# The node groups' output product on GpSimd, with the batch-norm rows formed ahead of the output transpose

## The chip, the cores and the metric

The kernel runs on one core of a Trainium2 chip. The metric is the device time of one execution in microseconds (us). The kernel before took 6279.27 us in the median of three runs (6274.27 to 6293.22).

## The reference

The reference is a chain of four graph layers over 100,000 nodes with 128 features and 25,000 edges, each with a residual and a layer norm behind it:

```python
x = _layernorm(x + L0(x, edges, edge_attr))   # message passing: two MLPs and a layer norm of its own
x = _layernorm(x + L1(x, edges))              # SAGE: relu(mean(h[src]) @ W_l + b + h @ W_r), twice
x = _layernorm(x + L2(x, edges, edge_weight)) # GCN with self loops, twice
x = _layernorm(x + L3(x, edges))              # attention over edges
# in L3:
mean, var = jnp.mean(x, axis=0), jnp.var(x, axis=0)
xn = (x - mean) * rsqrt(var + BN_EPS) * gamma + beta
e = leaky_relu(tanh(sum(xn @ k1 * xn))[src] + tanh(sum(xn @ k2 * xn))[dst])
out = relu(segment_sum(softmax_over_src(e) * (xn @ kernel)[dst], src))
```

Most nodes have no incoming edge, so for them every layer depends on the node's own row alone. The column means and variances of layer 3 run over all nodes.

## The kernel before

All 100,000 nodes are treated as if they had no edges, in 196 groups of 512 (`dense_stream`, L1107 to L1253). The 25,000 edges are sorted and handled in 49 groups of 512 by other streams (message, edge, rank, histogram), which also overwrite the rows of nodes with edges. A stream has two to four slots (buffer sets), and a slot takes every second to fourth group.

A node group lives in 128x512 tiles, with features on the partitions: `xr` is the raw block of rows, `xT` its transpose, `xc` a centred copy, `hT` a hidden layer, `z` a sum before its norm, `inv` a row of inverse deviations, `slot` the rank of each node. Its steps, by engine:

- SyncE queue `load`: four transfers into `xr` and one into `slot` (L1143, L1144). It waits until the slot's former group is stored and VectorE is done with it.
- VectorE `xT` transposes `xr` (L1213). Then twelve products on TensorE (L562) alternate with ScalarE (L1187 to L1206) and VectorE: `z0` to `z3` (L1222, bank plus bias plus residual), `y0`, `x1`, `x2` (L1226, `z` times `inv`; `x2` writes `xc`, which TensorE's next product reads).
- Behind the last variance ScalarE writes `inv3` (L1197, into `inv`) and `inv34` (L1201, into `xT`), two inverse deviations, as the last layer's norm is applied on top of the third's. VectorE then does `kept` (L1230: `inv` is zeroed where a node has edges), `x4` (L1234: `z` times `xT`, the group's output), `out` (L1216: the transpose of it into `xr`) and `x3` (L1238: `z` times `inv` into `xc`, with a sum per feature into `bn_dense`). ScalarE's `x3_squares` (L1206) sums the squares of `xc`.
- SyncE queue `out`: four stores of `xr` (L1150).

Four sweeps carry node groups: stage 1 with the message stream (52 groups, 4 slots), stage 2 with the first SAGE pass and the rank (68 groups, 4 slots), stage 3 with the second pass and a histogram (39 groups, 3 slots) and stage 4 with the third edge pass and the second rank (37 groups, 3 slots). Within a sweep each engine runs one fixed, repeated list. A step's place in it is worked out in `timetable`: the sum of the costs ahead of it in its stream's chain, divided by the chain's whole length, plus the slot's share. Costs are hand-written numbers at the end of `dense_stream`, and serve the order only. Every engine then takes its list in order and waits at semaphores.

On GpSimd stand the indirect transfers of the other streams, one instruction per 128 rows (L534 gathers, L539 scatters), and in stage 1 one addition of a 128x512 tile per message group (`msg_xb`, L1307).

Of the kernel before, what the change touches and what calls it, by code (L numbers as in the profile page):

```python
# [15 lines left out]
ALU = mybir.AluOpType  # L16
# [134 lines left out]
def build(nc, x, src, dst, edge_attr, edge_weight, w, out):  # L151
# [15 lines left out]
    with ctx:  # L167
        k = K()
# [36 lines left out]
        lanes = [Lane(sem, n, Lane.KINDS if n <= BANKS else Lane.INDEX_KINDS) for n in range(14)]  # L205
# [468 lines left out]

        def carried(dve, DV, step, k, b, slots):

            if b:
                dve.wait_ge(*DV.done(step, k, b - 1))
            elif not is_first(k):
                dve.wait_ge(*DV.done(step, k - 1, slots - 1))  # L680
# [426 lines left out]
        def dense_stream(part, lanes, banks, start, groups):  # L1107

            slots = len(lanes)
            xr, xT, xc, hT, z, inv, rank_of = tiles(part, f"dense{start}_", slots, "xr", "xT", "xc", "hT", "z", "inv", "slot")  # L1110
            rank_of = [t[:].bitcast(I32) for t in rank_of]
            PE = Steps(lanes, "pe_done", ["upd_h", "xc", "upd_o", "var0", "mix", "var1", "sage_h", "sage_o", "var2",
                                          "gcn_h", "gcn_o", "var3"])
            AC = Steps(lanes, "act_done", ["upd_h", "xc", "sq0", "inv0", "sq1", "inv1", "sage_h", "sq2", "inv2",
                                           "gcn_h", "sq3", "inv3", "inv34", "x3_squares"])
            DV = Steps(lanes, "dve_done", ["xT", "z0", "y0", "z1", "x1", "z2", "x2", "z3", "kept", "x4", "out", "x3"])
            LD = Steps(lanes, "loaded", [f"x{q}" for q in range(QUARTERS)] + ["slot"], 16)
            ST = Steps(lanes, "stored", [f"out{q}" for q in range(QUARTERS)], 16)

# [32 lines left out]
            def pe_part(pe, step, k, b):  # L1152
# [27 lines left out]
                    ins = features(bank, (W["gcn2"], hT[b]))  # L1180
                ins.then_inc(PE.sem[b], 1)

            def act_part(act, step, k, b):
                bank = banks[b]
                if step == "xc":
                    act.wait_ge(*PE.done(step, k, b))
                    ins = nc.scalar.activation(xc[b][:], bank[:], ACT.Copy)  # L1187
                elif step in ("upd_h", "sage_h", "gcn_h"):
                    act.wait_ge(*PE.done(step, k, b))
                    bias = colb[{"upd_h": "upd_b1", "sage_h": "sage_b1", "gcn_h": "gcn_b1"}[step]]  # L1190
                    ins = nc.scalar.activation(hT[b][:], bank[:], ACT.Relu, bias=bias[:])  # L1191
                elif step in ("sq0", "sq1", "sq2", "sq3"):
                    act.wait_ge(*DV.done("z" + step[-1], k, b))
                    ins = nc.scalar.activation(hT[b][:], z[b][:], ACT.Square)  # L1194
                elif step in ("inv0", "inv1", "inv2", "inv3"):
                    act.wait_ge(*PE.done("var" + step[-1], k, b))
                    ins = nc.scalar.activation(inv[b][:], bank[:], ACT.Abs_reciprocal_sqrt, bias=eps[:], scale=1.0 / D)  # L1197
                elif step == "inv34":

                    act.wait_ge(*PE.done("var3", k, b))  # L1200
                    ins = nc.scalar.activation(xT[b][:], bank[:], ACT.Abs_reciprocal_sqrt, bias=eps_twice[:],  # L1201
                                               scale=(1.0 + EPS) / D)
                elif step == "x3_squares":
                    act.wait_ge(*DV.done("x3", k, b))
                    at = new_columns(k, b)
                    ins = nc.scalar.activation(hT[b][:, at], xc[b][:, at], ACT.Square,  # L1206
                                               accum_out=bn_dense[:, 1, bass.ds(k * slots + (start + b), 1)])
                ins.then_inc(AC.sem[b], 1)

            def dve_part(dve, step, k, b):  # L1210
                if step == "xT":
                    dve.wait_ge(*LD.all(k, b))
                    ins = nc.vector.transpose(xT[b][:], xr[b][:])  # L1213
                elif step == "out":
                    dve.wait_ge(*DV.done("x4", k, b))
                    ins = nc.vector.transpose(xr[b][:], xT[b][:])  # L1216
                elif step in ("z0", "z1", "z2", "z3"):

                    made, bias, residual = {"z0": ("upd_o", 0, xc), "z1": ("mix", 3, xc), "z2": ("sage_o", 1, xT),
                                            "z3": ("gcn_o", 2, xc)}[step]  # L1220
                    dve.wait_ge(*PE.done(made, k, b))
                    ins = nc.vector.scalar_tensor_tensor(out=z[b][:], in0=banks[b][:], scalar=centred_col[:, bias:bias + 1],  # L1222
                                                         in1=residual[b][:], op0=ALU.add, op1=ALU.add)
                elif step in ("y0", "x1", "x2"):
                    dve.wait_ge(*AC.done("inv" + {"y0": "0", "x1": "1", "x2": "2"}[step], k, b))
                    ins = nc.vector.tensor_tensor({"y0": z, "x1": xT, "x2": xc}[step][b][:], z[b][:], inv[b][:], ALU.mult)  # L1226
                elif step == "kept":

                    dve.wait_ge(*AC.done("inv3", k, b))
                    ins = nc.vector.scalar_tensor_tensor(out=inv[b][:], in0=rank_of[b], scalar=0.0, in1=inv[b][:],  # L1230
                                                         op0=ALU.is_lt, op1=ALU.mult)
                elif step == "x4":
                    dve.wait_ge(*AC.done("inv34", k, b))
                    ins = nc.vector.tensor_tensor(xT[b][:], z[b][:], xT[b][:], ALU.mult)  # L1234
                elif step == "x3":
                    dve.wait_ge(*DV.done("kept", k, b))
                    at = new_columns(k, b)
                    ins = nc.vector.scalar_tensor_tensor(out=xc[b][:, at], in0=z[b][:, at], scalar=1.0, in1=inv[b][:, at],  # L1238
                                                         op0=ALU.mult, op1=ALU.mult,
                                                         accum_out=bn_dense[:, 0, bass.ds(k * slots + (start + b), 1)])  # L1240
                ins.then_inc(DV.sem[b], 1)
# [5 lines left out]
                     ("pe", "sage_h", 1), ("act", "sage_h", .9), ("pe", "sage_o", 1), ("dve", "z2", .9), ("act", "sq2", .9),  # L1247
                     ("pe", "var2", 1), ("act", "inv2", .9), ("dve", "x2", .9),
                     ("pe", "gcn_h", 1), ("act", "gcn_h", .9), ("pe", "gcn_o", 1), ("dve", "z3", .9), ("act", "sq3", .9),
                     ("pe", "var3", 1), ("act", "inv3", .7), ("act", "inv34", .9), ("dve", "kept", 0), ("dve", "x4", .9),  # L1250
                     ("dve", "out", .9), ("sp", "out", 0), ("dve", "x3", .9), ("act", "x3_squares", 3)]
            return Stream(lanes, groups, chain, {"sp": sp_part, "pe": pe_part, "act": act_part, "dve": dve_part, "free": free},
                          (PE, AC, DV, ST, LD))  # L1253


        def message_stream(part, lanes, banks):
# [708 lines left out]
```

## Time and profile before

The profiled execution took 6297.16 us; its span is 6295.4 us, and the mean granted TensorE clock 0.861 of full speed.

| engine | busy us | share of the span | instructions |
|---|---|---|---|
| TensorE, products | 5013.5 | 80% | 16002 |
| TensorE, weight loads | 2762.1 | 44% | 16002 |
| VectorE | 4117.9 | 65% | 9516 |
| ScalarE | 3026.3 | 48% | 6912 |
| GpSimd | 3360.9 | 53% | 3150 |

The stages used in the text are the stretches 925 to 2020, 2020 to 3230, 3230 to 4040 and 4040 to 4900 us. Ahead of them lie the sorting and the source chain, behind them the last edge pass and the attention, which hold no node groups.

In the rows, PE is TensorE, PEld its weight loads, DVE VectorE, ACT ScalarE, POOL GpSimd and SP SyncE; a q behind it is the engine's queue of transfers. `L1216` is line 1216 of the kernel. Buffer numbers are left out of names. In the view by stretch the columns are the stretch, its length, the busy us (and count) of PE, PEld, DVE, ACT and POOL, the granted clock, the share of time in which the transfer engines were busy, and GB/s. In a row of waits stand who waited for what, the us in all, how often, and the longest. In the timeline stand start, duration, engine, line and operation, output and inputs, and in brackets the idle time before it with what ended it. Durations of VectorE overlap by a few hundredths of a us with the next start.

### The profile page before, as it was taken

How to read it: one execution, taken by the hardware profiler on the slowest of the kernel's cores; microseconds unless marked ns; L12 is line 12 of the kernel's file. 1: busy time of each engine (PE TensorE's matmuls, PEld its weight loads, DVE VectorE, ACT ScalarE, POOL GpSimd, SP SyncE). 2: the span in 40 equal slices, each digit the busy share in tenths (PEclk: the TensorE clock that was granted, in tenths of full speed). 3: DMA queues.
4: the chain of work that ended last, by engine and by line, in shares of the span. 5: the costliest groups of instructions: out<-in, count | busy, mean ns of one | idle time of the engine just before them, and what ended most of it. 6: DMA issues, size and time to landing. Idle time of an engine off the chain costs nothing. (4 is left out here: it accounts for less than half of the span.)

```text
span 6295.4 us, 76065 instructions
## 1 busy us (share of the span) xinstructions
PE 5013.5 (80%) x16002; PEld 2762.1 (44%) x16002; DVE 4117.9 (65%) x9516; ACT 3026.3 (48%) x6912; POOL 3360.9 (53%) x3150
## 2 busy tenths in 40 slices
PE   2888879999998699999968888677777577677675
PEld 1656644444443243434334444333333466444443
DVE  4677856777776677777746666588888444355555
ACT  1544445555555466666645555444444222244443
POOL 3877746666662234343322222155554677677776
PEclk9988879999999899999989999899999555576766
DMA  2333334444543455555456666456665666422221
GB/s 56 121 112 113 115 107 87 103 97 98 103 98 64 109 124 124 127 122 126 107 131 155 168 168 162 118 133 146 156 152 132 186 187 188 120 61 63 61 63 47
DMA packets 1344260, 741.28 MB, mean 118 GB/s; under 512 B 1066447, under 2 KB 1069545, under 8 KB 1343936
## 3 DMA queue, kind: packets, MB, share of 16 engines
q1 hardware_dynamic: 1250032, 600.25, 38.8%
q0 software_dynamic: 94080, 139.49, 9.3%
q8 instruction: 42, 0.69, 0.0%
q14 instruction: 106, 0.86, 0.0%
HBM read 520.26 MB, written 222.30 MB: 118 GB/s over the span
## 5 line engine op out<-in xcount | busy, mean ns | idle before, releaser
L534 POOL DMA_INDIRECT edge_sr<-table,edge_s_idx x784 | 820.1, 1046 | 1091.5 <-DMA edge_s_idx<-src_row 825.3
L562 PE MATMUL bank<-dense__hT,ones 128*128 128x512 f32 x1568 | 857.2, 637 | 133.8 <-ACT dense__hT L1194 133.1
L1194 ACT ACTIVATE dense__hT<-dense__z 128x512 f32<-128x512 f32 x784 | 492.4, 628 | 865.2 <-DVE dense__z L1222 861.0
L539 POOL DMA_INDIRECT record<-rank_rec,rank_rank x392 | 415.9, 1061 | 903.4 <-DVE rank_rank L854 808.5
L1222 DVE SCALAR_TENSOR_TENSOR dense__z<-bank,centred_col,dense__xc 128x512 f32<-128x512 f32 x588 | 435.0, 740 | 351.5 <-PE bank L562 347.2
L1197 ACT ACTIVATE dense__inv<-bank,eps 128x512 f32<-128x512 f32 x784 | 529.5, 682 | 226.0 <-PE bank L562 225.6
L562 PEld LDWEIGHTS bank<-dense__hT,ones 128*128 128x128 f32 x1568 | 270.5, 196 | 542.0 <-ACT dense__hT L1194 440.0
L562 PE MATMUL bank<-dense__xT,w_upd_x 128*128 128x512 f32 x392 | 226.9, 662 | 192.0 <-DVE dense__xT L1213 191.8
L534 POOL DMA_INDIRECT msg_sr<-in_x_dram,msg_s_idx x196 | 185.3, 945 | 260.8 <-DMA msg_t_idx<-dst_gather_idx 215.1
L1213 DVE STREAM_TRANSPOSE dense__xT<-dense__xr 128x512 f32<-128x512 f32 x196 | 138.3, 706 | 247.3 <-DMA dense__slot<-slot_of 247.1
L562 PE MATMUL bank<-dense__xc,w_gcn 128*128 128x512 f32 x392 | 223.8, 654 | 92.2 <-DVE dense__xc L1226 90.6
L845 DVE SCALAR_TENSOR_TENSOR rank_same<-rank_dig,rank_dig_col,earlier 128x512 bf16<-128x512 f32 x392 | 290.1, 740 | 0.9
L534 POOL DMA_INDIRECT chain_xr<-in_x_dram,chain_idx x196 | 193.5, 987 | 158.1 <-DMA chain_idx<-src_gather_idx 109.2
L562 PE MATMUL bank<-dense__z,mix 128*128 128x512 f32 x392 | 228.3, 666 | 60.2 <-DVE dense__z L1226 55.4
L534 POOL DMA_INDIRECT msg_tr<-in_x_dram,msg_t_idx x196 | 243.7, 1243 | 59.7 <-issue 57.9
L550 PE MATMUL bank<-ident,edge_sr 128*128 128x128 f32 x784 | 143.5, 314 | 165.7 <-DMA edge_sr<-table,edge_s_idx 165.7
L539 POOL DMA_INDIRECT out_dram<-att_t,att_o_idx x196 | 216.9, 1107 | 74.9 <-issue 58.2
L534 POOL DMA_INDIRECT att_sr<-table,att_s_idx x196 | 210.9, 1076 | 74.7 <-issue 57.9
L1226 DVE TENSOR_TENSOR dense__xT<-dense__z,dense__inv 128x512 f32<-128x512 f32 x196 | 135.1, 689 | 167.7 <-ACT dense__inv L1197 167.7
L539 POOL DMA_INDIRECT out_dram<-edge_sr,edge_o_idx x196 | 206.9, 1056 | 59.8 <-issue 59.5
L534 POOL DMA_INDIRECT own_end_val<-slot_of,own_end_idx x196 | 208.3, 1063 | 52.7 <-issue 52.7
L562 PE MATMUL bank<-dense__xT,centre 128*128 128x512 f32 x392 | 215.5, 632 | 20.8 <-ACT dense__hT L1191 20.8
(350 smaller groups left out, 12972.3 us busy)
## 6 DMA issues: line engine op xcount, KB each, us to landing
dense__xr<-in_x_dram SPq DMA_DIRECT2D x784, 64.0 KB
dense__slot<-slot_of SPq DMA_DIRECT2D x196, 256.0 KB
edge_tr<-table SPq DMA_DIRECT2D x196, 256.0 KB, 2.7
edge_mask<-edge_rows SPq DMA_DIRECT2D x196, 256.0 KB, 3.8
edge_scale<-edge_rows SPq DMA_DIRECT2D x196, 256.0 KB, 4.5
out_dram<-dense__xr SPq DMA_DIRECT2D x780, 64.0 KB
hist_dig<-digit SPq DMA_DIRECT2D x98, 256.0 KB, 3.4
table<-chain_x SPq DMA_DIRECT2D x98, 256.0 KB, 2.1
```

The costliest lines, as they stand in the source:

```text
L534: pool.indirect_dma_start(out=rows_out, out_offset=None, in_=source, in_offset=bass.IndirectOffsetOnAxis(ap=idx[:, j:j + 1], axis=0)).then ...
L539: pool.indirect_dma_start(out=target, out_offset=bass.IndirectOffsetOnAxis(ap=idx[:, j:j + 1], axis=0), in_=rows_in, in_offset=None, **mor ...
L550: ins = nc.tensor.transpose(cols(target[:], j), rows(source, j), ident[:])
L562: ins = nc.tensor.matmul(target[:], weight[:], xT[:], start=(n == 0), stop=(n == len(terms) - 1))
L845: nc.vector.scalar_tensor_tensor(out=same[b][:], in0=dig[b][:], scalar=dig_col[b][:, j:j + 1], in1=earlier[:, j, :], op0=ALU.is_equal, op1 ...
L1194: ins = nc.scalar.activation(hT[b][:], z[b][:], ACT.Square)
L1197: ins = nc.scalar.activation(inv[b][:], bank[:], ACT.Abs_reciprocal_sqrt, bias=eps[:], scale=1.0 / D)
L1213: ins = nc.vector.transpose(xT[b][:], xr[b][:])
L1222: ins = nc.vector.scalar_tensor_tensor(out=z[b][:], in0=banks[b][:], scalar=centred_col[:, bias:bias + 1], in1=residual[b][:], op0=ALU.add ...
L1226: ins = nc.vector.tensor_tensor({"y0": z, "x1": xT, "x2": xc}[step][b][:], z[b][:], inv[b][:], ALU.mult)
```

## The change

`x4` is taken from VectorE's list and put into a list of GpSimd with a semaphore of its own, `pool_done`. It waits for `inv34` alone. VectorE's `out` waits for it. In the chain `x3` and `x3_squares` now stand ahead of `out` and the stores, with costs of .6 and .3, and the stores have cost 3. The chain's length is what it was, so other steps keep their places.

```diff
--- before.py
+++ after.py
@@ -1113,7 +1113,8 @@
                                           "gcn_h", "gcn_o", "var3"])
             AC = Steps(lanes, "act_done", ["upd_h", "xc", "sq0", "inv0", "sq1", "inv1", "sage_h", "sq2", "inv2",
                                            "gcn_h", "sq3", "inv3", "inv34", "x3_squares"])
-            DV = Steps(lanes, "dve_done", ["xT", "z0", "y0", "z1", "x1", "z2", "x2", "z3", "kept", "x4", "out", "x3"])
+            DV = Steps(lanes, "dve_done", ["xT", "z0", "y0", "z1", "x1", "z2", "x2", "z3", "kept", "x3", "out"])
+            PO = Steps(lanes, "pool_done", ["x4"])
             LD = Steps(lanes, "loaded", [f"x{q}" for q in range(QUARTERS)] + ["slot"], 16)
             ST = Steps(lanes, "stored", [f"out{q}" for q in range(QUARTERS)], 16)
 
@@ -1180,6 +1181,10 @@
                     ins = features(bank, (W["gcn2"], hT[b]))
                 ins.then_inc(PE.sem[b], 1)
 
+            def pool_part(pool, step, k, b):
+                pool.wait_ge(*AC.done("inv34", k, b))
+                nc.gpsimd.tensor_tensor(xT[b][:], z[b][:], xT[b][:], ALU.mult).then_inc(PO.sem[b], 1)
+
             def act_part(act, step, k, b):
                 bank = banks[b]
                 if step == "xc":
@@ -1212,7 +1217,7 @@
                     dve.wait_ge(*LD.all(k, b))
                     ins = nc.vector.transpose(xT[b][:], xr[b][:])
                 elif step == "out":
-                    dve.wait_ge(*DV.done("x4", k, b))
+                    dve.wait_ge(*PO.done("x4", k, b))
                     ins = nc.vector.transpose(xr[b][:], xT[b][:])
                 elif step in ("z0", "z1", "z2", "z3"):
 
@@ -1229,9 +1234,6 @@
                     dve.wait_ge(*AC.done("inv3", k, b))
                     ins = nc.vector.scalar_tensor_tensor(out=inv[b][:], in0=rank_of[b], scalar=0.0, in1=inv[b][:],
                                                          op0=ALU.is_lt, op1=ALU.mult)
-                elif step == "x4":
-                    dve.wait_ge(*AC.done("inv34", k, b))
-                    ins = nc.vector.tensor_tensor(xT[b][:], z[b][:], xT[b][:], ALU.mult)
                 elif step == "x3":
                     dve.wait_ge(*DV.done("kept", k, b))
                     at = new_columns(k, b)
@@ -1247,10 +1249,10 @@
                      ("pe", "sage_h", 1), ("act", "sage_h", .9), ("pe", "sage_o", 1), ("dve", "z2", .9), ("act", "sq2", .9),
                      ("pe", "var2", 1), ("act", "inv2", .9), ("dve", "x2", .9),
                      ("pe", "gcn_h", 1), ("act", "gcn_h", .9), ("pe", "gcn_o", 1), ("dve", "z3", .9), ("act", "sq3", .9),
-                     ("pe", "var3", 1), ("act", "inv3", .7), ("act", "inv34", .9), ("dve", "kept", 0), ("dve", "x4", .9),
-                     ("dve", "out", .9), ("sp", "out", 0), ("dve", "x3", .9), ("act", "x3_squares", 3)]
-            return Stream(lanes, groups, chain, {"sp": sp_part, "pe": pe_part, "act": act_part, "dve": dve_part, "free": free},
-                          (PE, AC, DV, ST, LD))
+                     ("pe", "var3", 1), ("act", "inv3", .7), ("act", "inv34", .9), ("dve", "kept", 0), ("pool", "x4", .9),
+                     ("dve", "x3", .6), ("act", "x3_squares", .3), ("dve", "out", .9), ("sp", "out", 3)]
+            return Stream(lanes, groups, chain, {"sp": sp_part, "pool": pool_part, "pe": pe_part, "act": act_part, "dve": dve_part, "free": free},
+                          (PE, AC, DV, PO, ST, LD))
 
 
         def message_stream(part, lanes, banks):
```

On VectorE in stage 3, at the end of a group in slot 2 (names with 2 belong to it, 0 and 1 to other groups), the list before was:

```order
L1230 SCALAR_TENSOR_TENSOR dense120__inv2<-dense120__slot2,dense120__inv2 128x512 [waits act_done6]
L1234 TENSOR_TENSOR dense120__xT2<-dense120__z2,dense120__xT2 128x512 [waits act_done6]
L1216 STREAM_TRANSPOSE dense120__xr2<-dense120__xT2 128x512 [waits dve_done6]
L1222 SCALAR_TENSOR_TENSOR dense120__z0<-bank4,centred_col,dense120__xT0 128x512 [waits pe_done4]
L1222 SCALAR_TENSOR_TENSOR dense120__z1<-bank5,centred_col,dense120__xc1 128x512 [waits pe_done5]
L603 TENSOR_TENSOR edge2_v3<-edge2_tr3,edge2_root3 128x512 [waits act_done3]
L1238 SCALAR_TENSOR_TENSOR dense120__xc2,bn_dense<-dense120__z2,dense120__inv2 128x512 [waits dve_done6]
L1561 TENSOR_TENSOR edge2_v0<-edge2_agg0,edge2_scale0 128x512 [waits dve_done0]
```

and now is:

```order
L1235 SCALAR_TENSOR_TENSOR dense120__inv2<-dense120__slot2,dense120__inv2 128x512 [waits act_done6]
L1240 SCALAR_TENSOR_TENSOR dense120__xc2,bn_dense<-dense120__z2,dense120__inv2 128x512 [waits dve_done6]
L1227 SCALAR_TENSOR_TENSOR dense120__z0<-bank4,centred_col,dense120__xT0 128x512 [waits pe_done4]
L1227 SCALAR_TENSOR_TENSOR dense120__z1<-bank5,centred_col,dense120__xc1 128x512 [waits pe_done5]
L603 TENSOR_TENSOR edge2_v3<-edge2_tr3,edge2_root3 128x512 [waits act_done3]
L1221 STREAM_TRANSPOSE dense120__xr2<-dense120__xT2 128x512 [waits pool_done6]
L1563 TENSOR_TENSOR edge2_v0<-edge2_agg0,edge2_scale0 128x512 [waits dve_done0]
```

`x4` is gone, `x3` (L1238, now L1240) follows `kept` at once, and `out` (L1216, now L1221) stands behind two `z` of other groups and an edge step, where `x3` stood.

On GpSimd in stage 2 `x4` (L1186) is put between the record scatters (L539, they wait for a rank) and the edge gathers (L534, they wait for a list of indices). One repeated round, as a piece of the difference:

```order
+L1186 TENSOR_TENSOR dense52__xT1<-dense52__z1,dense52__xT1 128x512
 L539 DMA record1<-rank0_rec2,rank0_rank2 25088x4 x4
 L534 DMA edge1_sr0<-table0,edge1_s_idx0 128x128 x4
+L1186 TENSOR_TENSOR dense52__xT2<-dense52__z2,dense52__xT2 128x512
 L539 DMA record1<-rank0_rec0,rank0_rank0 25088x4 x4
 L534 DMA edge1_sr1<-table0,edge1_s_idx1 128x128 x4
+L1186 TENSOR_TENSOR dense52__xT3<-dense52__z3,dense52__xT3 128x512
+L1186 TENSOR_TENSOR dense52__xT0<-dense52__z0,dense52__xT0 128x512
 L539 DMA record1<-rank0_rec1,rank0_rank1 25088x4 x4
```

Slot 3's `x4` stands behind four scatters and four gathers, the three others behind gathers of an earlier turn, and slot 0's directly behind slot 3's.

On the SyncE queue in stage 4 the stores of slot 1 stood ahead of an edge and a rank group's loads:

```order
L1150 DMA out_dram<-dense__xr 32x16x32 x4
L1439 DMA edge_s_idx<-src_row 128x4
L1442 DMA edge_tr<-table 128x512
L1443 DMA edge_mask<-edge_rows 128x512
L1444 DMA edge_scale<-edge_rows 128x512
L1446 DMA edge_weight<-edge_rows 128x512
L739 DMA rank_dig<-digit 128x512
L830 DMA rank_dig_col<-digit 128x4
L831 DMA rank_rec<-record 128x16
L1143 DMA dense__xr<-in_x_dram 32x16x32 x4
L1144 DMA dense__slot<-slot_of 128x512
```

and now stand behind them, directly ahead of the slot's own loads (the line numbers are one or two higher):

```order
L1441 DMA edge_s_idx<-src_row 128x4
L1444 DMA edge_tr<-table 128x512
L1445 DMA edge_mask<-edge_rows 128x512
L1446 DMA edge_scale<-edge_rows 128x512
L1448 DMA edge_weight<-edge_rows 128x512
L739 DMA rank_dig<-digit 128x512
L830 DMA rank_dig_col<-digit 128x4
L831 DMA rank_rec<-record 128x16
L1151 DMA out_dram<-dense__xr 32x16x32 x4
L1144 DMA dense__xr<-in_x_dram 32x16x32 x4
L1145 DMA dense__slot<-slot_of 128x512
```

The same holds for one slot in stage 3 and one in stage 2; the other slots' stores, and all of stage 1, keep their places on this queue.

## Rows read from the trace of the kernel before

**Rows 1.** Busy time by stage: stretch, its length, busy us of each engine, clock, DMA share.
```profile
925.00:2020.00 1095.00, 1012.22 (x2841) 475.07 (x2841) 764.38 (x2027) 609.35 (x1150) 700.22 (x637) 0.99 0.47 96
2020.00:3230.00 1210.00, 1027.42 (x3289) 441.35 (x3289) 868.69 (x1743) 684.64 (x1206) 421.44 (x408) 0.94 0.54 117
3230.00:4040.00 810.00, 695.25 (x2093) 383.07 (x2092) 511.40 (x874) 467.20 (x1246) 186.18 (x180) 0.97 0.62 155
4040.00:4900.00 860.00, 620.06 (x1978) 289.43 (x1978) 661.13 (x1343) 379.76 (x663) 417.84 (x392) 0.89 0.60 141
```

**Rows 2.** Waits of stage 2 (2020:3230): who waited for what, us in all, times, longest.
```profile
DVE dense__xT L1213 <- DMA dense__slot<-slot_of: 109.0, 36, 11.9
...
PE bank L562 <- DVE dense__xT L1213: 87.9, 48, 27.6
```

**Rows 3.** Waits of stage 3 (3230:4040).
```profile
DVE dense__xT L1213 <- DMA dense__slot<-slot_of: 55.4, 22, 5.2
...
PE bank L562 <- DVE dense__xc L1226: 29.3, 19, 2.0
...
PE bank L562 <- DVE dense__xT L1213: 12.1, 13, 2.4
```

**Rows 4.** Waits of stage 4 (4040:4900).
```profile
PE bank L562 <- DVE dense__xT L1213: 73.7, 30, 14.3
...
DVE dense__xT L1213 <- DMA dense__slot<-slot_of: 71.1, 35, 11.1
...
PE bank L562 <- DVE dense__xc L1226: 57.5, 26, 3.3
```

**Rows 5.** Timeline of VectorE, stage 3: start, us, instruction, idle before it.
```profile
3657.73 0.71 DVE L1216 STREAM_TRANSPOSE dense__xr<-dense__xT 128x512 f32<-128x512 f32 x1
...
3662.54 0.68 DVE L1238 SCALAR_TENSOR_TENSOR dense__xc<-dense__z,dense__inv 128x512 f32<-128x512 f32 x1
...
3672.96 0.71 DVE L1213 STREAM_TRANSPOSE dense__xT<-dense__xr 128x512 f32<-128x512 f32 x1 [3.67 <-DMA dense__slot<-slot_of]
```

**Rows 6.** Timeline of the SyncE queue, same stretch.
```profile
3658.68 1.97 SPq L1150 DMA_DIRECT2D out_dram<-dense__xr  x4
...
3664.80 3.06 SPq L1143 DMA_DIRECT2D dense__xr<-in_x_dram  x4
```

**Rows 7.** Groups by line: busy us, mean ns of one, idle before, releaser.
```profile
L1234 DVE TENSOR_TENSOR dense__xT<-dense__z,dense__xT 128x512 f32<-128x512 f32 x196 | 143.1, 730 | 1.8 <-ACT dense__xT L1201 1.6
...
L1307 POOL TENSOR_TENSOR msg_xb<-msg_tr,ln_b 128x512 f32<-128x512 f32 x49 | 63.0, 1285 | 0.8
```

**Rows 8.** Timeline of VectorE, stage 2.
```profile
2554.24 0.70 DVE L1216 STREAM_TRANSPOSE dense__xr<-dense__xT 128x512 f32<-128x512 f32 x1
...
2554.87 0.66 DVE L1226 TENSOR_TENSOR dense__xc<-dense__z,dense__inv 128x512 f32<-128x512 f32 x1
...
2555.46 0.68 DVE L1238 SCALAR_TENSOR_TENSOR dense__xc<-dense__z,dense__inv 128x512 f32<-128x512 f32 x1
```

**Rows 9.** Waits of stage 1 (925:2020), GpSimd.
```profile
POOL msg_sr L534 <- DMA msg_t_idx<-dst_gather_idx: 215.1, 46, 51.1
```

**Rows 10.** Timeline of VectorE and GpSimd in stage 1.
```profile
1479.03 2.15 DVE L1234 TENSOR_TENSOR dense__xT<-dense__z,dense__xT 128x512 f32<-128x512 f32 x1
...
1479.34 1.28 POOL L1307 TENSOR_TENSOR msg_xb<-msg_tr,ln_b 128x512 f32<-128x512 f32 x1
```

**Rows 11.** Timeline of VectorE, stage 4.
```profile
4400.81 0.70 DVE L1216 STREAM_TRANSPOSE dense__xr<-dense__xT 128x512 f32<-128x512 f32 x1
...
4403.24 0.68 DVE L1238 SCALAR_TENSOR_TENSOR dense__xc<-dense__z,dense__inv 128x512 f32<-128x512 f32 x1
```

**Rows 12.** DMA issues: KB each, median us from issue to landing.
```profile
table<-chain_x SPq DMA_DIRECT2D x98, 256.0 KB, 2.1
```

**Rows 13.** Timeline of GpSimd, stage 2.
```profile
2546.77 0.99 POOL L539 DMA_INDIRECT record<-rank_rec,rank_rank  x1 [8.90 <-DVE rank_rank L854]
...
2556.06 0.94 POOL L534 DMA_INDIRECT edge_sr<-table,edge_s_idx  x1 [0.31 <-issue]
```

## The prediction

> **What bounds the kernel now.** I read the busy times by stage first. Stages 1 to 4 are the four sweeps in which node groups run beside edge work; the change touches nothing outside them. In stage 1 TensorE is busy for 1012 of 1095 us, so it is the bound. In stages 2, 3 and 4 it is busy for 85, 86 and 72% of the stage, and VectorE and GpSimd for less than that, so there something else ends part of the time [rows 1].
>
> The waits of each stage say what. VectorE waits for a group's loads before the transpose `xT` 36 times (109.0 us) in stage 2, 22 times (55.4) in stage 3 and 35 times (71.1) in stage 4; TensorE then waits for `xT`, 87.9, 12.1 and 73.7 us [rows 2 to 4]. Its waits for `x2` (the write of `xc`), which VectorE delivers in order, are 29.3 and 57.5 us in stages 3 and 4 [rows 3, 4].
>
> The timeline shows why the loads are late. In stage 3 one slot goes: `out` 3657.73, `x3` 3662.54, next `xT` 3672.96 after 3.67 us idle for the slot numbers [rows 5]; on the SyncE queue its stores start at 3658.68 (1.97 us of issue) and the loads at 3664.80 (3.06 us) [rows 6]. So `out`, stores, loads, `xT` of one slot form a chain, and because VectorE works in order, a late `xT` delays the other slots' `out` as well. A delay of `out` in one slot therefore adds to the next slot's instead of lying beside it. This chain is the bound of the parts in which TensorE is not.
>
> **The change part by part.** (1) *`x4` leaves VectorE.* 196 products of 730 ns in the mean [rows 7]; but behind a product of this shape the next instruction starts 0.59 us after it did, 2554.87 to 2555.46 [rows 8], so I count 0.60 each, and 196 × 0.60 = 118 us leave it. That is worth time only where VectorE's order holds `x2` back: the 19 + 26 waits of rows 3 and 4, 0.6 each, −27 us. I take −20; bounds 0 and −118.
>
> (2) *`x4` on GpSimd.* The nearest row is the addition of the same shape, 1285 ns [rows 7]. It starts when `inv34` is there, somewhat before VectorE would have come to it, and what it adds to GpSimd, 196 × 1.285 = 252 us, falls into idle time in most slots. In stage 1 GpSimd waits 46 times, 215.1 us, for indices [rows 9], a latency that contains its own earlier results: each of 52 groups adds at most 1.2 us to that round, 62 us; but TensorE is the bound there, and `own_end` gathers come behind it. I take +5, bounds 0 and +62.
>
> (3) *A lock between the two engines.* VectorE's `x4` at 1479.03 took 2.15 us beside a GpSimd addition that began at 1479.34 [rows 10]; it should take 0.68. So a GpSimd product can hold a two-input VectorE instruction for its own length, 1.28 us. 196 such would be 251 us; the upper bound is that, the lower 0 as GpSimd can also fall into VectorE's idle time or beside transposes and instructions that read PSUM. I take +10 us: a hit in a quarter of the groups, of which one in six lies on the path (49 × 1.28 / 6). The Trainium skill, "SBUF — State Buffer", section "Who interferes with whom", says it as a rule: a VectorE instruction with two SBUF inputs contends with a GpSimd instruction that reads SBUF, and whoever issues first has the shared pair for the whole instruction. The 2.15 us agrees; by that rule alone the term could be anything up to the upper bound, since GpSimd can also be the one that waits, and `out` with it.
>
> (4) *`out` and `x3` change places.* The chain's length stays, so all other places in each engine's order stay; `out` stands where `x3` stood, and the shift of `out` is the distance from `out` to `x3` in the trace of before, less the 0.60 of the vanished `x4`:
> - stage 2: 2554.24 to 2555.46, 1.22 [rows 8], so +0.62 per group;
> - stage 3: 3657.73 to 3662.54, 4.81 [rows 5], two `z`, which wait for TensorE, and other work between, so +4.21;
> - stage 4: 4400.81 to 4403.24, 2.43 [rows 11], so +1.83.
>
> In stage 3 part is hidden: from the end of store issue, 3660.65, to the load, 3664.80, are 4.15 us [rows 6], because edge loads are queued between; stores need about 2.1 to land (the nearest landing, [rows 12]), so 2.1 is spare: +2.1 per group. In stage 4, and in one slot each of stages 2 and 3, the order of SyncE puts the stores behind those edge loads, directly ahead of the group's own loads, so nothing is spare there and I leave 1.83.
>
> One slot of stage 2 has more. Its `x4` stands on GpSimd behind four record scatters, which wait for the rank, and four edge gathers: 2546.77 to 2556.06 + 0.94 = 2557.00 [rows 13]. `x4` can only end at 2558.28; `out`, due at 2555.46 − 0.60 = 2554.86, is 3.4 us late. With it VectorE stands, and behind it on that engine `x2` of another group, which TensorE wants, and the next `z`. I take the 3.4; bounds 0 (the gathers' descriptors start earlier, as their wait for the rank comes sooner) and 4.6 with a lock of 1.28 on top.
>
> Per stage, groups by price: 51 × 0.62 + 17 × 3.4 = 90; 39 × 2.1 = 82; 37 × 1.83 = 68 us. These are full only where the loads bind, which is in 36 of 68, 22 of 39 and 35 of 37 groups [rows 2 to 4]: 90 × 0.53 = 48, 82 × 0.56 = 46, 68 × 0.95 = 65; together +159. That discount is my choice: it treats a group whose `xT` found its loads in place as one with slack enough. Bounds: 0 (every delay meets slack) and +240 (undiscounted).
>
> (5) *`x3_squares` 1.2 places earlier on ScalarE, a new semaphore:* `x3` is itself earlier, ScalarE is idle half of each stage; nothing either way (±10).
>
> Sum: −20 + 5 + 10 + 159 = +154. The profiled execution took 6297.16 us (span 6295.4), and the median of the runs is 6279.27, 0.28% below; 6297 + 154 = 6451 on the profile's basis is 6433 on the median's. I say 6430.
>
> **The rivals.**
> A, *faster*: the store-to-load chain has slack after all, for `xT`'s waits may only show that the loads are issued late by the order, not by the stores. Then `out` may be late for nothing, `x4` hides on GpSimd, and what stays is VectorE's relief at the 45 waits for `x2` (27 us) and a few us at `xT`: about 6240. It decides if the stores still land before the loads' turn, that is if `out` moves by less than the 2.1 us spare. For it: VectorE's relief is sure, and stage 3's rows show spare. Against: stage 4, where 35 of 37 groups wait and the spare goes with the new order.
>
> B, *neutral*: the same, with relief and delay in balance, 6280.
>
> C, *much slower*: GpSimd decides. Locks in all groups (up to 251 us, I take 60 on the path instead of 10) and stage 1's round, 62 us, in place of 5, with half of that hidden by TensorE, +26: 6430 + 50 + 26, some 6505. It decides if GpSimd's products wait behind gathers in more slots than one, or lock out VectorE where TensorE waits for it. Against: GpSimd is busy 35, 23 and 49% of stages 2, 3 and 4 [rows 1].
>
> D, *the relief is eaten by the clock*: more idle of TensorE might cost granted clock; it is 0.97 in stage 3 with 86% busy and 0.89 in stage 4 with 72% [rows 1]. Were stage 3 at 0.89, 695 × (0.97/0.89 − 1) = 62 us: 6492 with the forecast's own.
>
> **How the numbers follow.** Forecast 0.58; A 0.11; B 0.08; C 0.14; D 0.09. A measurement of this kernel can tell about 0.3% (19 us) from no change. Slower by more is the forecast, C and D, 0.81 less a rest of the forecast's low end, 0.80; within is B less a share, 0.08; faster is A and a bit of B, 0.12. The likeliest's own range is 6330 to 6520 (terms from +50, a third of the chain's, to +240). For 8 in 10 it reaches into B and up to C: 6270 to 6560.
>
> **What would show it.** Right: in stages 3 and 4 other instructions stand between `x3` and `out`, and `out` starts 2 to 5 us behind `x3`; `xT`'s waits for loads grow from 235 us (109.0 + 55.4 + 71.1) to over 300; TensorE's waits for `xT` grow; stage 1 lasts within 10 us of 1095; the stretches outside the four sweeps stay. `x4` on GpSimd 1.25 to 1.4 us. In stage 2 one `out` in four waits for GpSimd for 2 to 4 us. Wrong: `xT`'s waits do not grow while `out` is late (A or B); VectorE instructions beside `x4` in the mean over 0.1 us longer, or stage 1 longer by over 30 us (C); granted clock below 0.93 in stage 3 (D).

## The result and the profile after

The changed kernel takes 6639.98 us (6623.79 to 6645.06, four runs) against 6280.7 us before: a ratio of 1.0565, 95% interval 1.0541 to 1.059. The text goes by this ratio, which is 355 us more; the two medians lie 359 us apart. The profiled execution's span is 6636.9 us against 6295.4. The direction was right and the range (to 6560) too narrow: the loss is 2.3 times the forecast +154.

I first marked each stage by its first `xT` and its last `out` on VectorE in the timeline; the windows below are these marks, first of before, then of after. (The windows of [rows 1] were cut by eye; stage 3 begins at 3194, not 3230.)

```profile
935.00:2046.00 1111.00, 1027.28 (x2865) 479.38 (x2865) 776.24 (x2046) 620.75 (x1170) 696.74 (x634) 0.99 0.46 94
2082.00:3170.00 1088.00, 982.95 (x3200) 423.70 (x3200) 832.73 (x1666) 661.96 (x1165) 402.50 (x388) 0.98 0.55 120
3194.00:4054.00 860.00, 729.94 (x2161) 396.99 (x2161) 527.09 (x898) 481.64 (x1269) 197.50 (x192) 0.95 0.61 153
4074.00:4885.00 811.00, 612.74 (x1966) 287.00 (x1966) 650.55 (x1312) 374.02 (x651) 414.06 (x388) 0.91 0.62 145
```

```profile
934.00:2132.00 1198.00, 1040.31 (x2865) 486.95 (x2865) 824.85 (x1996) 618.51 (x1171) 733.93 (x686) 0.97 0.42 87
2171.00:3323.00 1152.00, 1003.66 (x3200) 446.35 (x3200) 811.34 (x1600) 665.45 (x1165) 498.61 (x456) 0.94 0.51 113
3350.00:4327.00 977.00, 762.42 (x2161) 407.92 (x2161) 541.14 (x860) 486.35 (x1271) 247.67 (x231) 0.88 0.52 135
4350.00:5229.00 879.00, 639.49 (x1966) 299.75 (x1966) 673.32 (x1277) 379.14 (x653) 456.48 (x425) 0.87 0.54 134
```

The columns are those of [rows 1]. The stages are 87, 64, 117 and 68 us longer, 336 together, and the stretches between and around them make up the rest. Nearly everything is in the four sweeps, as said, but stage 1 is among the large ones, which was not. In stages 1, 3 and 4 VectorE is busy for longer than before (824.85 against 776.24 us in stage 1) although 196 products have left it. TensorE does the same number of products at a lower granted clock, 0.88 instead of 0.95 in stage 3, and is busy for 32 us more there, 93 us more in all four; the other 243 us of the 336 are idle time of TensorE.

The groups by line of the changed kernel show why VectorE got no lighter:

```profile
L1186 POOL TENSOR_TENSOR dense__xT<-dense__z,dense__xT 128x512 f32<-128x512 f32 x196 | 258.3, 1318 | 1056.0 <-ACT dense__xT L1206 1055.0
...
L1240 DVE SCALAR_TENSOR_TENSOR dense__xc<-dense__z,dense__inv 128x512 f32<-128x512 f32 x196 | 244.6, 1248 | 5.0 <-DVE dense__inv L1235 1.4
...
L1235 DVE SCALAR_TENSOR_TENSOR dense__inv<-dense__slot,dense__inv 128x512 f32<-128x512 int32 x196 | 150.4, 767 | 44.2 <-ACT dense__inv L1202 43.1
...
L1221 DVE STREAM_TRANSPOSE dense__xr<-dense__xT 128x512 f32<-128x512 f32 x196 | 137.0, 699 | 42.8 <-POOL dense__xT L1186 42.8
```

`x4` on GpSimd takes 1318 ns, near the 1285 of [rows 7]. The 143.1 us that it cost on VectorE are gone, but `x3` now takes 1248 ns instead of the 0.68 us of [rows 8], 112 us more. `out` waits for GpSimd for 42.8 us only.

**Stage 1.** One meeting of the two engines, from the timeline of the changed kernel:

```profile
1519.79 1.30 POOL L1309 TENSOR_TENSOR msg_xb<-msg_tr,ln_b 128x512 f32<-128x512 f32 x1
1520.31 2.55 DVE L1240 SCALAR_TENSOR_TENSOR dense__xc<-dense__z,dense__inv 128x512 f32<-128x512 f32 x1
1521.02 1.29 POOL L1186 TENSOR_TENSOR dense__xT<-dense__z,dense__xT 128x512 f32<-128x512 f32 x1
...
1524.29 0.81 DVE L597 TENSOR_SCALAR msg_er<-msg_sr,msg_moments,msg_root 128x128 f32<-128x128 f32 x3
```

The message addition and `x4` follow each other at once on GpSimd, and VectorE's `x3`, begun inside the first, ends only after the second. It is the 2.15 us of [rows 10] with one product more. What it holds up shows on ScalarE and TensorE:

```profile
1523.01 0.63 ACT L1211 ACTIVATE dense__hT<-dense__xc 128x512 f32<-128x512 f32 x1 [1.95 <-DVE dense__xc L1240]
...
1523.82 0.57 ACT L1348 ACTIVATE msg_tT<-bank 128x512 f32<-128x512 f32 x1
```

```profile
1524.54 0.63 PE L550 MATMUL bank<-ident,msg_er 128*128 128x128 f32 x4 [2.00 <-ACT msg_tT L1348]
```

ScalarE's `x3_squares` (L1211) waits for the held `x3`. Behind it in ScalarE's list stand a small step of the message group, whose own input comes behind `x3` in VectorE's list, and `msg_tT`, the copy of a transposed message tile out of the bank, and TensorE's next transposes wait for that copy. The waits of the whole stage:

```profile
PE bank L550 <- ACT msg_tT L1348: 71.0, 46, 2.3
ACT dense__hT L1211 <- DVE dense__xc L1240: 69.7, 36, 2.0
```

In the kernel before the second of these was

```profile
ACT dense__hT L1206 <- DVE dense__xc L1238: 3.5, 4, 1.4
```

and the first does not occur there.

**Stage 3.** A slot's end in the changed kernel, GpSimd and VectorE; it answers to [rows 5]:

```profile
3842.57 1.27 POOL L1186 TENSOR_TENSOR dense__xT<-dense__z,dense__xT 128x512 f32<-128x512 f32 x1 [13.71 <-ACT dense__xT L1206]
```

```profile
3841.95 0.69 DVE L1235 SCALAR_TENSOR_TENSOR dense__inv<-dense__slot,dense__inv 128x512 f32<-128x512 int32 x1
3842.79 1.60 DVE L1240 SCALAR_TENSOR_TENSOR dense__xc<-dense__z,dense__inv 128x512 f32<-128x512 f32 x1
...
3847.99 0.75 DVE L1227 SCALAR_TENSOR_TENSOR dense__z<-bank,centred_col,dense__xT 128x512 f32<-128x512 f32 x1 [3.60 <-PE bank L562]
...
3849.52 0.70 DVE L1221 STREAM_TRANSPOSE dense__xr<-dense__xT 128x512 f32<-128x512 f32 x1
```

`x4` is done at 3843.84. `out` runs at 3849.52, 5.7 us later: in VectorE's list it stands behind two `z`, and the first waits 3.60 us for TensorE. GpSimd is not late here, the list is.

### The profile page after: what moved, and what is told of

Read it like the earlier page. It is cut to its first block and busy times, and to the rows that moved or that the text cites. A ratio compares the mean times of both kernels' runs of the same rounds, so it can differ in the third digit from the quotient of the medians.

```text
span 6636.9 us, 76221 instructions
## 1 busy us (share of the span) xinstructions
PE 5101.8 (77%) x16002; PEld 2811.8 (42%) x16002; DVE 4178.1 (63%) x9320; ACT 3035.5 (46%) x6912; POOL 3584.9 (54%) x3346
## 5 line engine op out<-in xcount | busy, mean ns | idle before, releaser
L534 POOL DMA_INDIRECT edge_sr<-table,edge_s_idx x784 | 816.6, 1042 | 413.1 <-issue 219.0
L562 PE MATMUL bank<-dense__hT,ones 128*128 128x512 f32 x1568 | 893.1, 662 | 132.3 <-ACT dense__hT L1199 130.7
L1186 POOL TENSOR_TENSOR dense__xT<-dense__z,dense__xT 128x512 f32<-128x512 f32 x196 | 258.3, 1318 | 1056.0 <-ACT dense__xT L1206 1055.0
L539 POOL DMA_INDIRECT record<-rank_rec,rank_rank x392 | 415.5, 1060 | 583.4 <-DVE rank_rank L854 483.9
L562 PEld LDWEIGHTS bank<-dense__hT,ones 128*128 128x128 f32 x1568 | 291.5, 206 | 528.4 <-ACT dense__hT L1199 401.5
L562 PE MATMUL bank<-dense__xT,w_upd_x 128*128 128x512 f32 x392 | 246.8, 715 | 312.8 <-DVE dense__xT L1218 312.3
L534 POOL DMA_INDIRECT msg_sr<-in_x_dram,msg_s_idx x196 | 185.3, 946 | 321.3 <-DMA msg_t_idx<-dst_gather_idx 275.6
L534 POOL DMA_INDIRECT chain_xr<-in_x_dram,chain_idx x196 | 192.6, 982 | 155.3 <-DMA chain_idx<-src_gather_idx 106.4
L539 POOL DMA_INDIRECT out_dram<-att_t,att_o_idx x196 | 215.6, 1100 | 74.9 <-issue 58.5
L562 PEld LDWEIGHTS bank<-dense__xT,w_upd_x 128*128 128x128 f32 x392 | 72.6, 210 | 429.6 <-DVE dense__xT L1218 400.8
L534 POOL DMA_INDIRECT att_sr<-table,att_s_idx x196 | 213.0, 1087 | 74.1 <-issue 58.2
L1240 DVE SCALAR_TENSOR_TENSOR dense__xc<-dense__z,dense__inv 128x512 f32<-128x512 f32 x196 | 244.6, 1248 | 5.0 <-DVE dense__inv L1235 1.4
L534 POOL DMA_INDIRECT msg_tr<-in_x_dram,msg_t_idx x196 | 215.4, 1099 | 59.7 <-issue 59.4
```

The lines of the kernel that those rows point to most:

```text
L534: pool.indirect_dma_start(out=rows_out, out_offset=None, in_=source, in_offset=bass.IndirectOffsetOnAxis(ap=idx[:, j:j + 1], axis=0)).then ...
L539: pool.indirect_dma_start(out=target, out_offset=bass.IndirectOffsetOnAxis(ap=idx[:, j:j + 1], axis=0), in_=rows_in, in_offset=None, **mor ...
L562: ins = nc.tensor.matmul(target[:], weight[:], xT[:], start=(n == 0), stop=(n == len(terms) - 1))
L1186: nc.gpsimd.tensor_tensor(xT[b][:], z[b][:], xT[b][:], ALU.mult).then_inc(PO.sem[b], 1)
```

## The experiments

Every ratio is against the kernel before, run beside it; us are the ratio less one, times 6281. "Stages" are the additions in us to before's four stages (1109.8, 1086.8, 858.8, 810.2), marked as above in one profiled execution each. Of each edit only the lines that carry it are shown, in part; the list of VectorE's step names is changed to match.

| run | ratio (95%) | us | stages 1 / 2 / 3 / 4 |
|---|---|---|---|
| changed kernel | 1.0565 (1.0541 to 1.059) | +355 | +87 / +64 / +117 / +68 |
| order alone | 1.0305 (1.0281 to 1.033) | +192 | +16 / +40 / +101 / +55 |
| GpSimd, old order | 1.0301 (1.0284 to 1.0318) | +189 | +52 / +69 / +2 / +66 |
| added product | 1.0144 (1.0124 to 1.0163) | +90 | +2 / +34 / +7 / +37 |
| added fill | 1.0031 (1.002 to 1.0042) | +19 | −4 / +1 / −4 / +12 |
| order and product | 1.0612 (1.0589 to 1.0636) | +384 | +96 / +88 / +117 / +86 |
| order and fill | 1.0391 (1.0373 to 1.0409) | +246 | +16 / +48 / +112 / +59 |
| order, stores in place | 1.0549 (1.053 to 1.0568) | +345 | +11 / +71 / +159 / +105 |
| out directly behind x3 | 1.0204 (1.0187 to 1.0222) | +128 | +92 / +36 / +5 / +11 |
| the same, x4 on GpSimd | 1.0476 (1.0447 to 1.0505) | +299 | +125 / +79 / +21 / +56 |
| kept behind the stores | 0.9967 (0.9954 to 0.9979) | −21 | −34 / −11 / +22 / +4 |
| and out directly behind x4 | 0.999 (0.9981 to 0.9999) | −6 | −16 / −42 / +19 / +22 |
| by stage | 0.9886 (0.9869 to 0.9903) | −72 | −35 / −43 / +1 / 0 |

**The order alone.** `x4` back on VectorE:

```diff
-("pool", "x4", .9), ("dve", "x3", .6), ("act", "x3_squares", .3), ("dve", "out", .9), ("sp", "out", 3)
+("dve", "x4", .9), ("dve", "x3", .6), ("act", "x3_squares", .3), ("dve", "out", .9), ("sp", "out", 3)
```

> x4 stays on VectorE, x3 and x3_squares stand ahead of out and the stores as in the changed kernel. Theory L (a GpSimd product locks VectorE's two-input instruction beside it, and out is late): only the late out is left, no lock, so +90 to +160 us over before, all of it in stages 2 to 4 (stage 1 within 15 us). Rival Q (GpSimd's queue: x4 waits behind transfers and delays them): within 20 us of before. Rival O (the order alone does everything): the whole +359.

+192 us. More than half of the loss comes without `x4` on GpSimd. It is above the range named, and its place is the one named: stages 2 to 4, with 16 us in stage 1. Worked out from the timeline as means over the groups of stage 3, `kept` to `out` grows from 1.33 to 5.94 us, store to load shrinks from 5.58 to 4.55 and load to `xT` from 7.73 to 6.65, while `xT` to `kept` grows from 50.0 to 55.8, which I read as every slot's late `xT` holding up the others in VectorE's list. The slot's round grows from 65.8 to 73.8 us. In the changed kernel the round is 75.2. The waits of stage 3 in this run say the same. They answer to those of [rows 3]; by the marks of this section the two are 67.3 and 39.7 us before:

```profile
DVE dense__xT L1213 <- DMA dense__slot<-slot_of: 150.2, 37, 11.2
...
PE bank L562 <- DVE dense__xT L1213: 116.0, 29, 27.0
```

**x4 on GpSimd in the old order.**

```diff
-("pool", "x4", .9), ("dve", "x3", .6), ("act", "x3_squares", .3), ("dve", "out", .9), ("sp", "out", 3)
+("pool", "x4", .9), ("dve", "out", .9), ("sp", "out", 0), ("dve", "x3", .9), ("act", "x3_squares", 3)
```

> x4 on GpSimd, but out and the stores stand ahead of x3 as before. Theory L: x3 no longer runs beside x4 (0.68 us again), but VectorE stands at out for the product, some 1.3 us less what x4 starts earlier; +80 to +200 us, stage 1 with +40 to +90 of it because VectorE is held either way. Rival Q: as slow as the changed kernel, +330 to +390. Rival O: within 20 us of before.

+189 us, within the range. In stage 3 the move costs 2 us instead of 117, though `out` waits for the product 27 times there, 33.3 us in all and 1.2 at most: the place of `out` was nearly all of that stage's loss (101 by the order alone). In stages 2 and 4 the move costs as much as in the changed kernel, and in stage 1 52 us, where `out` waits for the product 43 times, 79.9 us. The waits for GpSimd, stage 2's and stage 4's:

```profile
DVE dense__xr L1221 <- POOL dense__xT L1186: 74.1, 19, 4.7
```

```profile
DVE dense__xr L1221 <- POOL dense__xT L1186: 57.3, 25, 4.3
```

Stage 2 has 19 waits in 68 groups. Most are of the one slot in four whose `x4` stands behind eight indirect transfers ([rows 13]): its `kept` to `out` is 6.65 us in the mean against 2.53 before, while the other three slots are within 0.7 us of before.

**A product, or a fill, added beside.** The kernel before, with one of these at `x4`'s place (the scratch tile is 128x512 fp32 for the product, 128x1536 bf16 for the fill):

```diff
+wait_alone(pool, *AC.done("inv34", k, b))
+nc.gpsimd.tensor_tensor(scratch[b][:], ln_w[:], ln_b[:], ALU.mult).then_inc(PO.sem[b], 1)
```

```diff
+wait_alone(pool, *AC.done("inv34", k, b))
+nc.gpsimd.memset(scratch[b][:], 1.0).then_inc(PO.sem[b], 1)
```

> The kernel before with a product of two constant tiles added on GpSimd for each node group, at x4's place and behind inv34; nothing uses it but the slot's next load. VectorE keeps all its work. Theory L: each locks VectorE's x4, kept or x3 for up to 1.28 us; +100 to +200 us, stage 1 +60 to +100 of it, and VectorE's x4 takes 1.2 to 2.5 us in the mean of stage 1. Rival Q: also slower, by as much as the queue costs, with x4 at 0.7 us. Rival O: within 20 us.

> As the run with the added product, but GpSimd fills a tile of 128x1536 bf16 instead, which reads nothing and should last about as long (1.80 us for 2048 columns at the kernel's start, so some 1.35). Theory L: no lock, so within 30 us of before, and VectorE's instructions as long as before. Rival Q: as slow as the added product.

The product costs 90 us and the fill 19. They last equally long (1399 and 1384 ns in the mean), so 71 us are due to the product reading SBUF and 19 to GpSimd's time. The product's cost is a little below the range, and stage 1, where most of it was expected, has none: +2, with `x4` at 741 ns there and not the 1.2 us or more that were expected.

**The same two in the new order.** Both again, with the chain of the order-alone run.

> The run with the order alone, with a product of two constant tiles added on GpSimd at x4's place that nobody needs but the slot's next load. Theory L (lock and late out add up, and in stage 1 the lock falls on x3 and the message chain behind it): stage 1 60 to 90 us longer than in the order-alone run, in all +100 to +170 on top of its +192, at or above the changed kernel. If the changed kernel's further loss comes from out waiting for GpSimd instead: within 100 us of the order-alone run, stage 1 unchanged.

> As the run with the changed order and the added product, but GpSimd fills 128x1536 bf16 and reads nothing. Theory L (VectorE is locked out by a product that reads, and in stage 1 that lies in the message round): stage 1 within 25 us of the order-alone run's 1125, all four stages within 40 us of its sum, so about +190 to +230 over before. Rival Q (GpSimd's occupation): as slow as with the product, +380, stage 1 about 1200.

Here the product adds 192 us to the order's own 192 and the fill 54. The product's further 138 us, give or take 20 by the intervals, are the lock; the stages put 80 us of it in stage 1, as expected, but the product's 192 in all are above the 100 to 170 named. VectorE's `x3` of stage 1, first with the product, then with the fill:

```profile
L1245 DVE SCALAR_TENSOR_TENSOR dense__xc<-dense__z,dense__inv 128x512 f32<-128x512 f32 x52 | 82.8, 1593 | 0.0
```

```profile
L1245 DVE SCALAR_TENSOR_TENSOR dense__xc<-dense__z,dense__inv 128x512 f32<-128x512 f32 x52 | 44.2, 850 | 0.0
```

With the fill stage 1 lasts 1125.8 us, half a us more than with the order alone (1125.3 us). So a lock's price depends on what stands at its place in VectorE's list: 2 us in stage 1 in the old order, where the product costs as good as nothing, 80 in the new one. It depends on who waits behind it, too: in stage 3 `x3` takes 1449 ns in the mean with the product and 684 with the fill, and the stage is only 5 us longer (+117 against +112). The fill's total, +246, lies above the upper end expected, 230: GpSimd's time costs 54 us here, against 19 in the old order.

**The stores left in place.** The order alone, with the stores where they had been in the SyncE list:

```diff
-("dve", "out", .9), ("sp", "out", 3)
+("dve", "out", 0), ("sp", "out", 3.9)
```

> As the run with the order alone (x4 on VectorE, x3 ahead of out), but the stores keep the place in the SyncE queue's list that they had in the kernel before, ahead of the edge loads. If the moved stores are what costs: back to within 60 us of before. If the late out on VectorE costs by itself: within 40 us of the run with the order alone (+192), the queue now standing at the store's wait.

+345 us, 153 more than the order alone; neither number was met. The moved stores were not what cost: left ahead of the edge loads they make these wait for the late `out` as well, and stage 3 is 159 us longer. That the change moves them behind those loads saves 153 us.

**A smaller delay.** `x3` ahead of `out`, but `out` and stores at their old places, so that `out` is late by `x3` alone; once with `x4` on VectorE and once on GpSimd:

```diff
-("dve", "x3", .6), ("act", "x3_squares", .3), ("dve", "out", .9), ("sp", "out", 3)
+("dve", "x3", 0), ("dve", "out", .9), ("sp", "out", .9), ("act", "x3_squares", 3)
```

> x4 on VectorE, x3 ahead of out, but out and the stores keep the places in the lists that they had in the kernel before, so out is later by x3's 0.6 us alone. Theory L's loop (what counts is how late out is): +10 to +60 us, about a quarter of the order-alone run's +192. If x3's place ahead of out costs by itself: as much as the order-alone run.

> The changed kernel (x4 on GpSimd, x3 ahead of out) with out and the stores at the places of the kernel before. Theory L: the late out goes (about -190), the locks and stage 2's product behind its queue stay: +120 to +220 over before, stage 3 within 30 us of before. If the lock and the late out only cost together: below +100.

In stages 3 and 4 the theory holds: with `kept` to `out` at 1.83 and 2.68 us instead of 5.94 and 5.31 the loss is 5 and 11 us instead of 101 and 55. In stage 2 it is 36 us of the 40, so there the smaller delay bought next to nothing. In all both runs missed their ranges, by stage 1: 92 us there with nothing added to GpSimd. Here the message addition alone meets `kept`, which takes 1531 ns in the mean of 52 where it takes 769 in the order-alone run:

```profile
L1230 DVE SCALAR_TENSOR_TENSOR dense__inv<-dense__slot,dense__inv 128x512 f32<-128x512 int32 x52 | 79.6, 1531 | 4.6 <-ACT dense__inv L1197 4.6
```

TensorE's waits for ScalarE's squares (L1194, which need a `z` that stands behind `kept`) are 57.7 us in 50 waits in this stage, against 22.4 in 18 before. That fits, but whether the lock is the whole of the 92 us was not tested.

**An earlier out.** The kernel before with `kept` behind the stores; then also with `out` at `x4`'s own place; then by stage:

```diff
-("dve", "kept", 0), ("dve", "x4", .9), ("dve", "out", .9), ("sp", "out", 0), ("dve", "x3", .9)
+("dve", "x4", .9), ("dve", "out", .9), ("sp", "out", 0), ("dve", "kept", 0), ("dve", "x3", .9)
```

```diff
-("dve", "x4", .9), ("dve", "out", .9), ("sp", "out", 0), ("dve", "kept", 0), ("dve", "x3", .9)
+("dve", "x4", 0), ("dve", "out", .9), ("sp", "out", .9), ("dve", "kept", 0), ("dve", "x3", .9)
```

> The kernel before with kept put behind the stores, in front of x3, so x4 and out come 0.6 us earlier on VectorE; nothing leaves VectorE. Theory L's loop (the place of out sets the round of a slot: out, stores, loads, xT): 0.6 us less per group in stages 2 to 4, at most 144 x 0.6 = 86 us, I expect 20 to 60 us faster than before. If the loop has slack on this side (it is a bound only once out is late): within 15 us of before.

> As the run with kept behind the stores, and out directly behind x4, its stores as early as that allows. From x4 to out now lie 1.3 to 2.9 us less 0.6 in between in the mean of a stage. Theory L's loop: faster than the run with only kept moved, 40 to 120 us below before. If the loop has slack on this side: within 15 us of before; z and x3 of other groups are up to 0.6 us later, so up to 20 us slower is possible.

> A version against the kernel before, x4 on VectorE throughout: kept behind the stores in stage 1, out directly behind x4 as well in stage 2, stages 3 and 4 as before, each taken from the run in which its stage was shortest (1075.6, 1044.9, and before's 858.8 and 810.2 us). If the stages don't influence one another: 76 us below before, a ratio of 0.988. If a stage's gain is given back in the next or was a chance of that execution: between 0.995 and 1.000.

The first is 21 us faster, at the low end of what was expected, but by luck: it was to come from stages 2 to 4, and these together lose 15 us while stage 1 gains 34. The second is 6 us faster, which is a miss. A late `out` costs much, but an early one gives little: in the second run stage 2 gains 42 us, stages 3 and 4 lose. Why they lose was not tested; what differs there is that `kept` comes 4.8 us later in stage 3. The third takes the first's order in stage 1, the second's in stage 2 and the old one in the others. It is 72 us faster than before, and its stages last 1074.5, 1044.0, 860.1 and 810.6 us, each within 2 us of the run that it was taken from. So here a stage's order could be chosen alone.

## Why the prediction was wrong

**What bounds the kernel.** That `out`, stores, loads and `xT` form a chain through VectorE's list held in stages 3 and 4. In stage 2 `xT`'s waits for its loads, 97.1 us before by the marks, are 96.2 in the changed kernel, though 120.0 with the order alone. For stage 1 the prediction took from TensorE's 1012 of 1095 us that it is the bound, and from that, that a delay elsewhere is mostly covered. That did not hold. Within the marks TensorE is idle for 84 us before and 158 in the changed kernel, and busy for 13 more; these 74 and 13 are the stage's 87. Almost all of the new idle time is the row shown above, 71.0 us of waiting for ScalarE's `msg_tT` behind the held `x3`. The same row is 21.1 us with the order alone, 26.5 with the fill and 61.7 with the product. What ended TensorE's remaining waits were steps of VectorE and ScalarE, and a delay of these came on top. The message group's indices are not in this path: GpSimd's waits for them grow from 164.0 to 224.3 us within the marks, but TensorE has no wait for a transfer in stage 1 in either trace.

**The change part by part.** The step that failed most is part 3, the lock's cost.

1. *VectorE's relief, −20.* The kernel that differs from the changed one by `x4` still on VectorE and a like product on GpSimd is at 1.0612, the changed one at 1.0565, some 30 us apart. The intervals touch, and the difference also holds `out`'s waits for GpSimd, so this is a size and no more.
2. *Stage 1, +5, bounds 0 to 62.* For GpSimd's own 1.2 us, which is what this part priced, +5 was near: the fill adds half a us to this stage over the order alone. The stage's +87 is made of the order, 16, and for the rest mostly the lock, 80 by the product. Outside stage 1 GpSimd's time has a price that the sum gave only to one slot of stage 2: 54 us in all by the fill, give or take 20.
3. *The lock, +10, bounds 0 to 251.* The mechanism was the right one, and so the upper bound; the value taken was too low by more than ten times. By the pair of runs it is 138 us. I had taken a hit in a quarter of the groups and one in six of these on the path, with no row for either share. But `x3` waits for `kept` and `x4` for `inv34`, which ScalarE delivers one behind the other, so the two are due together: in stage 1 37 of 52 `x3` took over 1 us, in stage 3 27 of 39. And in stage 1 ScalarE and then TensorE wait for `x3`, so a hit there is on the path. The product held VectorE and the fill did not: `x3` takes 1102 ns in the mean with the product and 725 with the fill (680, 684 and 673 in stages 2 to 4; in stage 1 it still meets the message addition), `x4` on VectorE 733 and 683 ns. The rule of the Trainium skill, "SBUF — State Buffer", section "Who interferes with whom", that a VectorE instruction with two SBUF inputs contends with one of GpSimd that reads SBUF and not with one that only writes it, fits both runs.
4. *The late `out`, +159.* Measured alone +192. The per-group prices gave 42, 82 and 68 us for stages 2 to 4 without the queued slot; measured are 40, 101 and 55. What failed is the discount by the share of groups whose `xT` waited for its loads, 0.53 and 0.56 in stages 2 and 3: a group that finds its loads in place in the old rhythm does not do so once the others are late. In stage 3 `xT` waits in 23 of 39 groups before and in 37 with the order alone, and the discounted 46 stands against 101, more than the full 82. The late slot of stage 2 was there in the changed kernel, smaller: 15 waits of `out` for GpSimd with 40.7 us, 2.7 each, for the 3.4 said.
5. *The rest.* `x3_squares` was not tested by itself.

So the 355 us are 192 (order), 54 (GpSimd's time), 138 (lock) and about −30 (relief, less `out`'s waits for GpSimd). That these add up proves nothing, as each is the difference of two neighbouring runs. Against the forecast, the lock is 128 us over its term, GpSimd's time 49 over the 5 and the late `out` 33 over 159. And each price holds for its order only: the lock cost 71 in the old order and 138 in the new, and GpSimd's time 19 and 54.

**The rivals.** C, GpSimd decides, came nearest: locks that count and a longer stage 1, on top of the late `out`. It was priced 76 us above the forecast, where 201 were missing, and the longer stage 1 came by the lock and not, as C had it, by GpSimd's time in the round of the indices. D, the clock, took place in part: 0.95 to 0.88 in stage 3, near the 0.89 that it named, and TensorE is busy for 32 us more for the same 2161 products. The order alone brings most of this (0.90). How much of that is on the path, no run separates; it is contained in each run's figures. A and B fell.

**The signs named.** `out` 2 to 5 us behind `x3` (6.7 in the slot shown) was seen, and longer waits of `xT` (338.5 us in the three stages for 235.5 by like marks), but these in stages 3 (148.5 for 67.3) and 4 (93.8 for 71.1) only. Stage 1 was to last within 10 us of before and did not. Both signs of C were seen, stage 1 longer by over 30 us and VectorE's instruction beside `x4` longer by over 0.1 us (`x3`, 1248 ns for 678), and so was that of D, a granted clock under 0.93 in stage 3.

## What to carry to other kernels

When engines work through fixed lists, moving an instruction off a busy engine is worth only the time for which something waited for it, and moving another one behind a wait costs that wait in every slot: look at what stands between the old and the new place before counting what was relieved. Price a lock between VectorE and GpSimd by the instructions that are released by the same event, not by an even spread, and then by who waits for the held one: 38 of 52 held `x3` cost 80 us in stage 1, and 27 of 39 in stage 3 cost 5. And an engine that is busy for 92% of a stage does not cover delays elsewhere. Look at what ends its remaining waits, and at what stands ahead of that in the list of the engine that it waits for.

## What the runs showed of the hardware

VectorE's instruction was held through two GpSimd products that followed each other: 2.55 us for `x3` beside 1.30 and 1.29, and the message scan took up to 3.88 us beside the same pair where it takes 1.24. There was no turn between them. A fill of the same length on GpSimd left VectorE's `x4` at 683 ns, and in stage 3 `x3` at 684 where the product made it 1449. That 0.6 us more or less in VectorE's list could switch a lock on in 31 of 52 groups (`kept` over 1 us, 0.68 otherwise), in a stage 92 us longer with no work added to GpSimd, I had not expected.
